# A fused image tower layer on eight cores: expert sums in one PSUM bank opened by a product of zeros, values products earlier, all engine orders rewritten

## What was changed

Five things change. (1) Both halves of a group's sum lie side by side in one bank (370 of 512 columns for group 0, 222 for group 1), so `SUM` is bank 3 for group 0 and bank 4 for group 1. A new `clear(k)` writes zeros over both halves by one product of a zero tile `nought`, typed float32r, as the only one with `start=True`; `offsets` and all `experts` products then add with `start=False`. POOL sets `nought` to zero once. (2) The first layer's keys and queries take tiles 0 and 1 in one batch of 185 columns, and tile 2 alone. (3) `values` and `values_out` of the first layer stand earlier in PE's and ACT's order. (4) The other bank numbers are given out anew. (5) The orders of PE, ACT and DVE are rewritten; on SP `spread_weights` is written one expert at a time, in the same order. Also `sum_out(2)` is one addition over both halves in place of two, `experts` signals once where it signalled twice, and `offsets(1)` moves from the end to before `experts(0, 6)`.

```diff
-BATCHES = (((0,), (1,), (2,)), ((0,), (1,), (2,)))
+BATCHES = (((0, 1), (2,)), ((0,), (1,), (2,)))
-SCORES, OUT, SUM = (0, 1), 2, ((3, 4), (0, 1))
+SCORES, OUT, SUM = (0, 1), 2, (3, 4)
...
+        nought = sb("nought", [P, DC * max(n1 - n0 for n0, n1 in COLS)], F32R)
...
+                pool.memset(nought[:, :].bitcast(F32), 0.0).then_inc(nought_made, 1)
...
@@ ACT, first layer
             queries_out(0, 0)
+            values_out(0, 1)
             tokens_out(0, 2)
+            exps(0, 0)
             queries_out(0, 1)
-            exps(0, 0)
-            queries_out(0, 2)
+            values_out(0, 2)
             probs_out(0, 0, 0)
             probs_out(0, 0, 1)
-            values_out(0, 1)
             exps(0, 1)
-            values_out(0, 2)
...
@@ ACT, second layer
             tokens_out(1, 1)
-            values_out(1, 0)
+            weights_out(0)
             gate_exps(1)
+            queries_out(1, 1)
             values_out(1, 1)
-            weights_out(0)
-            queries_out(1, 1)
             tokens_out(1, 2)
...
@@ PE
+            def clear(k):
+                n0, n1 = COLS[k]
+                if k == 0:
+                    pe.wait_ge(nought_made, 1)
+                take(SUM[k], y_sb, GROUPS[k][-1] + 1)
+                pe.matmul(bank(SUM[k])[:, 0:DC * (n1 - n0)], nought[:, 0:P], nought[:, 0:DC * (n1 - n0)], start=True, stop=True)
...
                 for c in range(DC):
+                    to = bank(SUM[k])[:, c * (n1 - n0):(c + 1) * (n1 - n0)]
                     for i in range(DC):
-                        last = pe.matmul(bank(SUM[k][c])[:, 0:n1 - n0], we[:, i, e * D + c * P:e * D + (c + 1) * P], xw[:, e, i, n0:n1],
-                                         start=(e == 0 and i == 0), stop=(e == E - 1 and i == DC - 1))
-                    last.then_inc(ex_ps, 1)
+                        last = pe.matmul(to, we[:, i, e * D + c * P:e * D + (c + 1) * P], xw[:, e, i, n0:n1],
+                                         start=False, stop=True, skip_group_check=True)
+                last.then_inc(ex_ps, 1)
...
             turn_tokens(0, 1)
+            values(0, 0)
             keys(0, 0)
-            values(0, 0)
             queries(0, 0)
-            keys(0, 1)
+            values(0, 1)
             turn_tokens(0, 2)
             scores(0, 0)
+            keys(0, 1)
             queries(0, 1)
-            keys(0, 2)
-            queries(0, 2)
             scores(0, 1)
+            values(0, 2)
             turn_probs(0, 0, 0)
             turn_probs(0, 0, 1)
-            values(0, 1)
-            values(0, 2)
             scores(0, 2)
...
+            keys(1, 1)
+            turn_tokens(1, 2)
+            queries(1, 2)
             scores(1, 0)
-            turn_tokens(1, 2)
+            values(1, 2)
             turn_weights(1)
-            queries(1, 2)
-            values(1, 2)
             keys(1, 2)
             scores(1, 1)
             turn_probs(1, 0, 0)
             turn_probs(1, 0, 1)
-            experts(0, 0)
+            clear(0)
             offsets(0)
             attend(1, 0)
+            scores(1, 2)
             turn_probs(1, 1, 0)
+            experts(0, 0)
+            turn_outputs(1, 0)
+            experts(0, 1)
             turn_probs(1, 1, 1)
-            experts(0, 1)
+            scores(1, 3)
             experts(0, 2)
+            turn_probs(1, 2, 0)
+            experts(0, 3)
+            experts(0, 4)
+            experts(0, 5)
             turn_weights(2)
             attend(1, 1)
...
+            clear(1)
+            offsets(1)
             experts(0, 6)
             experts(0, 7)
+            experts(1, 0)
+            experts(1, 1)
+            turn_probs(1, 2, 1)
             turn_probs(1, 3, 0)
             turn_probs(1, 3, 1)
...
             turn_outputs(1, 2)
+            experts(1, 5)
             turn_outputs(1, 3)
-            offsets(1)
+            experts(1, 6)
             experts(1, 7)
...
@@ DVE
+                g0, g1 = COLS[k]
+                dve.wait_ge(ex_ps, E * (k + 1))
                 dve.wait_ge(at_made, ADDED[t])
-                if t < TILES - 1:
-                    dve.wait_ge(ex_ps, DC * E * (k + 1))
-                    sums_of = ps[:, SUM[k][0] * BANK:(SUM[k][1] + 1) * BANK].rearrange("p (c w) -> p c w", w=BANK)[:, :, first:first + m]
-                    dve.tensor_tensor(yT[:, :, n0:n0 + m], sums_of, tb[:, :, n0:n0 + m], ALU.add).then_inc(y_sb, 1)
-                else:
-                    for c in range(DC):
-                        dve.wait_ge(ex_ps, DC * E * (k + 1) - (1 - c))
-                        dve.tensor_tensor(yT[:, c, n0:n0 + m], bank(SUM[k][c])[:, first:first + m], tb[:, c, n0:n0 + m], ALU.add).then_inc(y_sb, 1)
+                sums_of = bank(SUM[k])[:, 0:DC * (g1 - g0)].rearrange("p (c w) -> p c w", c=DC)[:, :, n0 - g0:n0 - g0 + m]
+                dve.tensor_tensor(yT[:, :, n0:n0 + m], sums_of, tb[:, :, n0:n0 + m], ALU.add).then_inc(y_sb, 1)
...
             embed_stats(2)
             centred(2)
+            tokens(2)
             spread_keys(0, 0)
-            tokens(2)
+            less_max(0, 0)
             spread_keys(0, 1)
-            less_max(0, 0)
-            spread_keys(0, 2)
             less_max(0, 1)
             less_max(0, 2)
             divide(0, 0)
...
             logits(0)
             normed(1)
             top_two(0)
+            residual(2)
+            combine(0)
+            residual_stats(2)
+            logits(1)
+            normed(2)
+            top_two(1)
             spread_keys(1, 0)
-            combine(0)
-            residual(2)
-            logits(1)
-            residual_stats(2)
-            top_two(1)
-            normed(2)
             combine(1)
             spread_keys(1, 1)
             less_max(1, 0)
+            spread_keys(1, 2)
+            less_max(1, 1)
+            weighted(0, 0)
             logits(2)
-            weighted(0, 0)
-            less_max(1, 1)
+            divide(1, 0)
+            weighted(0, 1)
+            less_max(1, 2)
+            weighted(0, 2)
+            add_attended(0)
+            weighted(0, 3)
+            less_max(1, 3)
+            weighted(0, 4)
             top_two(2)
-            weighted(0, 1)
+            weighted(0, 5)
             combine(2)
-            weighted(0, 2)
-            divide(1, 0)
-            spread_keys(1, 2)
-            weighted(0, 3)
-            weighted(0, 4)
-            divide(1, 1)
-            less_max(1, 2)
-            weighted(0, 5)
             weighted(0, 6)
             weighted(0, 7)
-            less_max(1, 3)
+            divide(1, 1)
             weighted(1, 0)
             weighted(1, 1)
-            divide(1, 2)
+            sum_out(0)
             weighted(1, 2)
             weighted(1, 3)
             weighted(1, 4)
             weighted(1, 5)
             weighted(1, 6)
             weighted(1, 7)
-            add_attended(0)
-            sum_out(0)
+            divide(1, 2)
             divide(1, 3)
+            add_attended(1)
             last_stats(0)
-            last_normed(0)
-            add_attended(1)
             add_attended(2)
             sum_out(1)
             add_attended(3)
+            last_normed(0)
             sum_out(2)
```

More of the change, by code:

```diff
@@ L243, in send_values, with spread_weights @@
                                      vrow[S * i:S * i + SENT, t, g, :, :, :]).then_inc(in_v[t], 16)
-            def spread_weights(k):
+            def spread_weights(k, e):
                 n0, n1 = COLS[k]
-                sp.wait_ge(c_sb, GROUPS[k][-1] + 1)
-                for e in range(E):
-                    sp.dma_start(cb[:, e, n0:n1], combT[e:P:E, n0:n1].unsqueeze(1).to_broadcast([P // E, E, n1 - n0])).then_inc(in_cb[k][e], 16)
+                if e == 0:
+                    sp.wait_ge(c_sb, GROUPS[k][-1] + 1)
+                sp.dma_start(cb[:, e, n0:n1], combT[e:P:E, n0:n1].unsqueeze(1).to_broadcast([P // E, E, n1 - n0])).then_inc(in_cb[k][e], 16)
             def store(t):
@@ L277, in _ @@
             send_values(1, 1)
-            spread_weights(0)
-            send_values(1, 2)
-            spread_weights(1)
+            spread_weights(0, 0)
+            spread_weights(0, 1)
+            spread_weights(0, 2)
+            spread_weights(0, 3)
+            spread_weights(0, 4)
+            spread_weights(0, 5)
+            spread_weights(0, 6)
+            spread_weights(0, 7)
+            send_values(1, 2)
+            spread_weights(1, 0)
+            spread_weights(1, 1)
+            spread_weights(1, 2)
+            spread_weights(1, 3)
+            spread_weights(1, 4)
+            spread_weights(1, 5)
+            spread_weights(1, 6)
+            spread_weights(1, 7)
             store(0)
@@ L495, in _ @@
             tokens_out(1, 0)
-            queries_out(1, 0)
             outputs_out(3)
             gate_exps(0)
+            queries_out(1, 0)
+            values_out(1, 0)
             tokens_out(1, 1)
-            values_out(1, 0)
+            weights_out(0)
```

(34 more changed lines are left out.)

56 lines of the change are left out of this document (20 added, 36 removed).

## The computation

```python
z = layernorm(patches, ln1_g, ln1_b) @ W_proj + b_proj         # 36 patches of 768 numbers per image
h = concat([cls, layernorm(z, ln2_g, ln2_b)]) + pos_emb        # 37 tokens x 256 per image
q, k, v = h @ Wq.T + bq, h @ Wk.T + bk, h @ Wv.T + bv          # 16 heads of 16
h = norm(h + softmax(q k / 4) v @ Wo.T + bo)                   # first layer
q, k, v = h @ W_qkv + b_qkv                                    # second layer
gate = softmax(h @ W_gate + b_gate); combine = its top 2 of 8, else 0
moe = sum_e combine[e] * (h @ W_experts[e] + b_experts[e])     # 8 experts, 256 x 256 each
out = norm(h + softmax(q k / 4) v + moe)
```

## Baseline

| what | value |
|---|---|
| median of 3 runs | 96.5 us (96.48, 96.5, 97.7) |
| the profiled execution | 96.72 us |
| its span, slowest core (core 4) | 95.2 us |
| spans of the 8 cores | 92.2 to 95.2 us |
| PE busy, core 4 | 83.4 us, 88% |
| DVE, ACT, POOL busy | 57.6, 27.1, 16.8 us |

### Profiler output for the unedited kernel

How to read it: one execution, slowest core, us unless ns; L and a number is a source line. 1 busy time by engine, 2 the same in 40 slices (tenths; PEclk the granted TensorE clock), 3 DMA queues, 4 the chain that set the end, 5 groups by cost and what they waited for, 6 DMA issues and landing times.

```text
span 95.2 us, 2570 instructions; the slowest of 8 cores (92.2 to 95.2 us)
## 1 busy us (share of the span) xinstructions
PE 83.4 (88%) x822; PEld 69.0 (72%) x822; DVE 57.6 (60%) x150; ACT 27.1 (28%) x83; POOL 16.8 (18%) x37
## 2 busy tenths in 40 slices
PE   2969989999999983989999968979999999999910
PEld 2556757778898763677878947868988999999700
DVE  3871558638598374244257879498959875413780
ACT  1520042023355667015107144643113413000000
POOL 5923065743200000020011024000000000002040
PEclk9999999999999999555589999999999999999995
DMA  1899999998110122210000122454223300000103
GB/s 22 258 186 263 257 323 363 378 296 306 60 48 0 32 61 71 88 29 0 0 0 0 44 73 78 115 146 100 69 69 96 79 24 0 7 0 0 38 0 96
DMA packets 7007, 9.70 MB, mean 102 GB/s; under 512 B 2193, under 2 KB 5682, under 8 KB 6866
## 3 DMA queue, kind: packets, MB, share of 16 engines
q1 hardware_dynamic: 6848, 9.45, 34.6%
q10 hardware_dynamic: 146, 0.08, 0.4%
HBM read 6.34 MB, written 0.31 MB: 70 GB/s over the span
## 4 chain that ended last, share of the span: by engine, by line
PE 62%; SPq 12%; issue 8%; DVE 7%; DMA 4%; POOL 1%; ACT 1%; POOLq 1%; DVEq 1%; ACTq 0%
PE ps L694 18%; SPq L242 12%; PE ps L569 11%; PE ps L600 6%; PE ps L656 6%; PE ps L644 5%; PE ps L538 4%; PE ps L632 3%; DMA cb<-combT 2%; DMA vbd<-vrow 2%; PE ps L579 2%; PE ps L675 2%; PE ps L618 2%; PE ps L548 1%; PE ps L665 1%
## 5 line engine op out<-in xcount | busy, mean ns | idle before, releaser
L694 PE MATMUL ps<-xw,we 128*128 128x185 f32 (+1 forms) x128 | 19.1, 301 | 0.7 <-DVE xw L985 0.7
L694 PEld LDWEIGHTS ps<-xw,we 128*128 128x128 f32 x128 | 17.4, 191 | 1.1 <-issue 1.1
L341 POOL TENSOR_TENSOR rstd<-mv,half 111x1 f32<-111x1 f32 (+1 forms) x6 | 3.3, 548 | 61.0 <-DVE mv L1018 31.3
L569 PE MATMUL ps<-wp,xT 128*111 128x256 f32 (+1 forms) x36 | 10.7, 451 | 0.8 <-DVE xT L849 0.8
L436 ACT ACTIVATE pT<-ps 101x296 f32<-101x296 f32 x16 | 6.2, 417 | 14.2 <-PE ps L644 14.2
L569 PEld LDWEIGHTS ps<-wp,xT 128*111 128x111 f32 (+1 forms) x36 | 7.1, 208 | 3.4 <-issue 1.3
L656 PE MATMUL ps<-vbd,pT 101*37 101x34 f32 x256 | 7.2, 217 | 1.9 <-DMA vbd<-vrow 1.8
L656 PEld LDWEIGHTS ps<-vbd,pT 101*37 101x37 f32 x256 | 6.3, 132 | 3.5 <-issue 3.4
L644 PE MATMUL ps<-cst,prob 101*101 101x101 f32 x64 | 8.5, 277 | 0.0
L644 PEld LDWEIGHTS ps<-cst,prob 101*101 101x101 f32 x64 | 7.3, 183 | 1.2 <-issue 0.9
L896 DVE SCALAR_TENSOR_TENSOR kz<-ps,cst 128x444 f32<-128x444 f32 (+1 forms) x12 | 7.0, 623 | 1.5 <-PE ps L600 1.3
(11 more groups left out here) (91 smaller groups left out, 109.2 us busy)
## 6 DMA issues: line engine op xcount, KB each, us to landing
we<-in_we SPq DMA_DIRECT2D x1, 2048.0 KB, 15.9
vbd<-vrow SPq DMA_DIRECT2D x32, 51.0 KB, 2.0
wb<-in_wb SPq DMA_DIRECT2D x1, 776.0 KB, 11.8
wp<-in_wp SPq DMA_DIRECT2D x3, 256.0 KB, 5.4
wa<-in_wa SPq DMA_DIRECT2D x1, 768.0 KB, 11.1
cb<-combT SPq DMA_DIRECT2D x8, 92.5 KB, 2.2
xr<-in_xr SPq DMA_DIRECT2D x2, 336.0 KB, 7.8
cb<-combT SPq DMA_DIRECT2D x8, 55.5 KB, 2.0
```

Source lines behind the costliest of these rows:

```text
L569: last = pe.matmul(bank(b)[0:XW[t], 0:D], xT[t][:, f, :], wp[:, f, :], start=(f == 0), stop=(f == FC - 1))
L694: last = pe.matmul(bank(SUM[k][c])[:, 0:n1 - n0], we[:, i, e * D + c * P:e * D + (c + 1) * P], xw[:, e, i, n0:n1], start=(e == 0 and i == ...
```

## A guess before measuring

TensorE's own work was taken as the bound, except where it waits for what SP issues. Terms -0.95 - 1.82 + 0.3 - 3.9 + 0.6 - 0.7 + 0.5 - 0.2 = -6.2 give 90.5 us, range 88.9 to 94.2.

## Measured

New time over old: 0.9479, so faster.

The changed kernel takes 91.78 us (median of 4 runs, 90.83 to 92.21) against 96.56 us for the kernel before beside it; the ratio is 0.9479, with a 95% interval of 0.9325 to 0.9632. It is faster, 1.3 us short of the forecast of 90.5 and inside its range. All ratios here leave out slow executions (over 1.5% above the fastest of their kernel, or with one die behind the other at a lower clock), so that they aren't quotients of the medians. The profiled execution took 92.21 us, 0.4 above the median; its slowest core is 4 again, so the two traces can be laid side by side.

What follows compares the result with a forecast made beforehand.

Steps and rivals of the forecast that it cites:

- Early values: First layer: attend(0, 1) and attend(0, 2) find their values, so waits of 1.44 and 0.38 us go: -1.82 us.
- the term +0.3: First layer: new PE gaps of 0.45 and 0.25 us in the pair's own chain, less an old wait of 0.46.
- The clock: 38 to 48 us on core 4: the clock holds at the 2.4 GHz level instead of falling: -3.9 us.
- The first rival: The clock falls again for a part, at new second-layer gaps of 0.9 and 0.45 us: 92.8 us, chance 20%.
- Merged batch: First layer: keys and queries of tiles 0 and 1 take 2.70 us in one batch instead of 3.66: -0.95 us.
- Second layer until the experts: Second layer: tile 2's token wait of 0.69 us goes, new waits of 0.9 and 0.45 come: +0.6 us.
- First expert: Before the first expert products: the 0.69 us wait for xw goes, -0.7; the last group's transfers cost nothing.
- Zero products: clear(0) and clear(1), 370 and 222 columns, one float32r instruction each: +0.5 us.
- End: After the experts: offsets(1) and turn_outputs(1, 3) out of the way, one addition for both halves: -0.2 us.
- The prediction's own milestones: Changed kernel: the last expert product ends near 83 us, and the span becomes 89.0 us.
- One wait for another: Rival: first-layer attend or transfers stay as late as before, the gap and clock fall remain: 95.4 us, chance 9%.

Runs made afterwards that it cites:

- the second layer alone: The changed kernel with the first layer of the kernel before (three batches, late values): 96.4 us, ratio 0.9949.
- late values: The changed kernel with only values(0, 1), values(0, 2) and their copies put back behind the first turn_probs: 98.19 us, ratio 1.017.
- the repeated kernel: The changed kernel run again with nothing edited: 92.09 us, ratio 0.9452 against the kernel before.
- the first layer alone: The kernel before with the changed kernel's first layer (wide batch, early values, their banks), second layer and experts as before: 93.03 us, ratio 0.9594.

## Afterwards

### Why the prediction was right, and where its steps missed

- **Early values, right.** Both waits for `vbd` are gone, as forecast. The new gaps in front of `attend(0, 1)` are 0.23 (issue), 0.27 and 0.45 us, 0.95 in all where 0.45 + 0.25 were taken, and 0.48 for ACT's `pT` at 40.44 was not foreseen. The first layer's stage is 1.0 us longer than forecast, and these gaps are 0.7 of it: the term +0.3 was too small.
- **The clock, right**, and the largest term. It holds at the 2.4 GHz level on all 8 cores from 28 to 60 us. TensorE's busy time on core 4 fell by 4.4 us; less the merge's 0.95 and with 0.46 for the zero products added back, 3.9 of it is the clock, as forecast, and the second layer alone gave 3.8 for 10 us at the low level. The first rival, a partial fall at the new gaps, did not occur: a gap of 0.70 us left the clock alone. The reason given, that the gaps left are a third of the old ones, isn't borne out, as a gap of 2.51 us left the clock alone and on core 0 of the kernel before it fell to 0.58 behind one of 0.91 (PE's timeline, 55.19). That it held on every core is in part luck.
- **Merged batch, right in size**: -0.95 forecast, 0.9 to 1.0 measured in two pairs of kernels. The isolated gap that the prediction weighed against the row, 0.04 us for the whole merge, is far off. At 74 columns have 0.110 us an instruction, almost as much as at 111. The Trainium skill (TensorE: Matmul & The Clock Gate, LDWEIGHTS (loading the stationary operand)) states that a weight load takes its columns over 1.2 GHz, 0.107 us for 128. The trace agrees, with 0.110 at 74 columns: the narrow products cost their weight load, and the merge halves the loads.
- **Second layer until the experts, partly.** The wait for tile 2's tokens went; the two new ones are 0.70 and 0.38 us where 0.9 and 0.45 were forecast. Yet the stage took 18.1 us and not 17.5. The named waits are shorter than forecast, so the walk was short of work somewhere, and the runs don't say where.
- **First expert, half right.** The wait of 0.69 us before `experts(0, 0)` is gone. "The first lands 1.6 us before `experts(1, 0)` needs it, so I cost this at nothing" failed on most cores. On core 4 TensorE was ready at 73.09, 3.53 us after the issue. With a landing at 2.0 and 0.4 for `xw` the slack would have been 1.1 us; the copy came 1.9 us later. The price named for lost cover, +1, fits: the interval is 0.6 to 1.5 us longer with the wait.
- **Zero products, mis-sized on the path.** Their rows hold 0.25 + 0.21 = 0.46 us, as taken (0.5), but leaving them out changed the interval by nothing, with the wait for `xw` behind them or without it.
- **End, wrong sign.** -0.2 was forecast, and the mean tail grew by 0.24. The prediction's own milestones (83 and 89.0) leave 6.0 us for the end, 0.3 more than before, and so contradict its term. The prediction counted DVE's instructions and not what starts when: one addition over both halves can't begin before the last product, and with halves the first runs under the products of the second. Two halves took 0.4 us off the tail. What moving `offsets(1)` and `turn_outputs(1, 3)` gave lies ahead of the tail, and no run gives it apart.
- **A rival's price.** "One wait for another" was put at 95.4 us, without the sum's +0.6 for the second layer and with nothing for what the moved products leave behind. The run with late values took 98.2: its transfers were late again, the clock fell, and the place of the moved products stood empty for 1.09 us.

The sum was -6.2 us and the span fell by 4.5. The stages' misses of +1.0, +0.6 and +0.2 us are the difference, but for 0.1 of rounding and start; they all went one way, and the range held them. In the third, the wait at group 1 hides that the expert stage itself ran 0.9 us better than forecast: on core 4 of the repeated kernel, without the wait, it took 24.05 us.

### What to carry to other kernels

Look for what the first gap of a stage does to the clock and price it: of what values made early gave on core 4, 1.8 us were waits and 3.9 slower products behind them. Ask also what fills the place of an operation that is moved. A slack of 1 us on a landing of 2 us is thin when some landings take 4, and on 8 cores the slowest one sets the time, so an order that makes all cores alike can beat one with a better mean. A last addition is best split where its first half can run under the products of the second.

### What the hardware showed beyond expectation

- Waits of the same kind behaved differently. In the kernel with late values the clock held after 1.26 us and fell after 1.71 more on core 2, and fell after 1.30 on core 0; with the second layer alone it held through 1.05 and 1.67 us on core 5, and with the first layer alone through 2.51. Before, it fell behind the gap of 1.44 us. The length of one wait doesn't tell whether the clock falls.
- A low clock hides part of its price where a transfer is awaited: 3.8 us of slower products made the interval 2.6 us longer.
- A float32r product is one recorded instruction, 0.25 us to the next for 370 columns, where an f32 one has two. Behind another of its kind it is 0.17.
- A packet of 0.02 MB of instructions took 0.9 to 1.9 us, and on all 16 cores of the changed kernel's two profiles one copy landed 1.0 to 1.2 us after its end, 1.3 to 2.2 us late.
